# Graph layer with routed experts: a merged opening, a re-shared block loop, and scatters issued ahead of gathers

## The diff under test

In the first pass the scatter of the tile three back is issued ahead of each gather instead of behind it. In the opening, the high and low halves of the rank prefix stand on different partitions of one tile, so that two matmuls per block replace three; the first four blocks' ranks are issued earlier on TensorE; row statistics, their aggregation and the tile tables stand between the rank blocks on VectorE; h is written in pieces of eight blocks; some loads change order, and the first group of one-hots is issued ahead of the load of the weights. In the block loop the PSUM copy into ST[:, 1] moves from VectorE to ScalarE, ScalarE's square root for r_std goes to the end of the turn, and the router's weights are transposed inside the pipeline's start.

```diff
 # GpSimd, first pass
                         gather(u, EDGE, edge, D, edges_in[u])
-                        gather(u, SRC, h_dram, 0, got[u])
                         if u >= 3:
                             send(u - 3, loads)
+                        gather(u, SRC, h_dram, 0, got[u])
                     for u in range(UNROLL - 3, UNROLL):
                         send(u, loads)
...
 # ScalarE, opening
-            a.dma_start(h_dram[0:(NBLK - 1) * P, :]...,
-                        h_sb[:, 0:(NBLK - 1) * D]).then_inc(h_out, 16)
+                if (b + 1) % H_PART == 0:
+                    b0 = b + 1 - H_PART
+                    a.wait_ge(h_rows, b + 1)
+                    a.dma_start(h_dram...[:, b0 * D:(b + 1) * D],
+                                h_sb[:, b0 * D:(b + 1) * D]).then_inc(h_out, 16)
...
-            a.wait_ge(h_out, 32)
-            ... load of w_fwd, w_back
             a.wait_ge(flag_ready, 1)
+            keyed(0)
+            a.wait_ge(h_out, 64)
+            ... load of w_fwd, w_back
-            with a.Fori(0, W_GROUP) as k:
+            with a.Fori(1, W_GROUP) as k:
                 keyed(k)
...
 # ScalarE, block loop, turn(i)
+                if has(i, 1):
+                    a.wait_ge(sT_ready[1], i + 1)
+                    a.activation(ST[:, 1], ps[1][:, 0:6 * P].rearrange("p (k n) -> p k n", k=6),
+                                 ACT.Copy).then_inc(st_copied[1], 1)
...
-                if has(i, 2):        # r_std: moved from ahead of the copy of ST[:, 0]
-                    ... ACT.Sqrt ... then_inc(r_std, 1)
...
+                if has(i, 2):        # to the end of the turn
+                    ... ACT.Sqrt ... then_inc(r_std, 1)
...
 # VectorE, opening
             for b in range(NBLK):
                 v.wait_ge(rank_ready, b + 1)
                 if b:
                     v.wait_ge(rank_read, b)
                 v.tensor_tensor(po, po, rank_ps[b % RPS], ALU.max).then_inc(rank_read, 1)
+                if b < 6:
+                    statistics(7 + 3 * b, 10 + 3 * b)
+                elif b == 6:
+                    aggregated()
+                elif b == 8:
+                    scales()
+                elif b == 14:
+                    tables()
...
 # VectorE, block loop
-            v.wait_ge(rows_in, 16 * 6)
-            v.wait_ge(rwT_ready, 1)
-            done(v.tensor_copy(rwT, ps[3][:, 512:512 + 2 * NX]))
...
-                if has(i, 0):
-                    v.wait_ge(sT_ready[1], i + 2)
-                    v.tensor_copy(ST[:, 1], ps[1][:, 0:6 * P]...).then_inc(st_copied[1], 1)
...
+                if i == 1:
+                    v.wait_ge(rows_in, 16 * 6)
+                if i == 4:
+                    v.wait_ge(rwT_ready, 1)
+                    v.tensor_copy(rwT, ps[3][:, 512:512 + 2 * NX]).then_inc(rwT_copied, 1)
...
 # TensorE, opening
-                nc.tensor.matmul(r_ps, pick, pre_hi[0:NBLK, 0:RC], start=False, stop=False)
-                nc.tensor.matmul(r_ps, pick, pre_lo[0:NBLK, 0:RC], start=False, stop=True)
+                    nc.tensor.matmul(r_ps, pick, parts[0:KR, 0:RC], start=False, stop=True)
...
+            ranks(0, RPS)
             pe.wait_ge(past_ready, 1)
...
+            ranks(RPS, NBLK)
 # TensorE, block loop
-            pe.wait_ge(rows_in, 16 * 6)
-            ... two transposes of router_w
-            pe.wait_ge(rwT_copied, 1)
+                if i == 3:
+                    router_turned()
+                if i == DEPTH - 1:
+                    pe.wait_ge(rwT_copied, 1)
```

More of the change, by code:

```diff
@@ L42 @@
 NONE = -1048576.0
+LO = 32
+KR = LO + (N + P - 1) // P
+H_PART = 8
 FULL = E // P
@@ L137, in gnn_ffn @@
         prefix = carve(RC)
-        pre_hi = carve(RC, BF16)
-        pre_lo = carve(RC, BF16)
+        parts = carve(RC + 1, BF16)
         row_i = low_i
@@ L154, in gnn_ffn @@
         half_b = carve(NBLK)
-        one_col = carve(2 * NBLK, BF16)
-        ident_h = carve(P, BF16)
+        one_col = carve(NBLK + KR, BF16)
+        both = carve(NBLK)
+        both_h = carve(NBLK + 1, BF16)
         ones_h = carve(P, BF16)
@@ L271, in gnn_ffn @@
         f_o_ps = [banks[5 + i][:, 0:D] for i in range(3)]
-        t_ps = banks[0][0:NBLK, 0:RC]
+        t_ps = banks[0][0:KR, 0:RC]
         tot_ps = [banks[2][:, 0:NBLK], banks[1][:, 0:NBLK]]
@@ L289, in _ @@
         def _(sp):
-            for i, k in ((FROM, src), (TO, dst)):
+            for i, k in ((TO, dst), (FROM, src)):
                 sp.dma_start(keys[0:RP, i * RC:(i + 1) * RC],
@@ L294, in _ @@
             sp.wait_ge(const_ready, 3)
-            sp.dma_start(x_sb[:, 0:(NBLK - 1) * D],
-                         x[0:(NBLK - 1) * P, :].rearrange("(p b) d -> p (b d)", p=P)).then_inc(x_in, 16)
-            sp.dma_start(x_sb[0:TAIL, (NBLK - 1) * D:], x[(NBLK - 1) * P:N, :]).then_inc(x_in, 16)
             last = (RP - 1) * RC
@@ L301, in _ @@
                          dst[last + 1:E].rearrange("(a c) -> a c", a=1)).then_inc(next_in, 16)
+            sp.dma_start(x_sb[:, 0:(NBLK - 1) * D],
+                         x[0:(NBLK - 1) * P, :].rearrange("(p b) d -> p (b d)", p=P)).then_inc(x_in, 16)
+            sp.dma_start(x_sb[0:TAIL, (NBLK - 1) * D:], x[(NBLK - 1) * P:N, :]).then_inc(x_in, 16)
             sp.wait_ge(const_ready, EMPTY_AT)
@@ L434, in _ @@
             g.memset(empty.rearrange("p (a w) -> p a w", w=SENT)[:, :, SENT - 1], NONE).then_inc(const_ready, 1)
-            g.memset(one_col[:, NBLK - 1:NBLK], 1.0).then_inc(const_ready, 1)
+            g.memset(one_col[:, NBLK - 1:NBLK + LO:LO], 1.0).then_inc(const_ready, 1)
             g.memset(ones_m[:, :], 1.0).then_inc(const_ready, 1)
@@ L485, in _ @@
             g.nop().then_inc(tables_done, 1)
-            g.wait_ge(h_out, 32)
+            g.wait_ge(h_out, 64)
             g.wait_ge(from_init, 16 * (NBLK + 1))
@@ L564, in _ @@
             a.nop().then_inc(st_copied[0], 1)
+            a.nop().then_inc(st_copied[1], 1)
             a.nop().then_inc(xT_copied, 1)
@@ L586, in _ @@
                              scale=sm(0, NBLK)[:, b:b + 1], bias=sm(2, NBLK)[:, b:b + 1]).then_inc(h_rows, 1)
+                if (b + 1) % H_PART == 0:
+                    b0 = b + 1 - H_PART
+                    a.wait_ge(h_rows, b + 1)
+                    a.dma_start(h_dram[0:(NBLK - 1) * P, :].rearrange("(p b) d -> p (b d)", p=P)[:, b0 * D:(b + 1) * D],
+                                h_sb[:, b0 * D:(b + 1) * D]).then_inc(h_out, 16)
             a.wait_ge(h_rows, NBLK)
-            a.dma_start(h_dram[0:(NBLK - 1) * P, :].rearrange("(p b) d -> p (b d)", p=P),
-                        h_sb[:, 0:(NBLK - 1) * D]).then_inc(h_out, 16)
             a.dma_start(h_dram[(NBLK - 1) * P:N, :], h_sb[0:TAIL, (NBLK - 1) * D:]).then_inc(h_out, 16)
@@ L630, in keyed @@
                     one_hot(n, u, key_blk[:, u:u + 1])
-            with a.Fori(0, W_GROUP) as k:
+            a.wait_ge(flag_ready, 1)
+            keyed(0)
+            a.wait_ge(h_out, 64)
+            wr = w_raw.rearrange("p (d o i) -> p d o i", d=2, o=2)
+            for i, w in ((TO, w_fwd), (FROM, w_back)):
+                a.dma_start(wr[:, i], w.rearrange("(o p) i -> p o i", p=P)).then_inc(w_in, 16)
+            with a.Fori(1, W_GROUP) as k:
                 keyed(k)
@@ L660, in turn @@
                     a.activation(sm(2, 1), sm(12, 2)[:, 1:2], ACT.Sqrt, bias=eps_c).then_inc(x1_std, 1)
-                if has(i, 2):
-                    b = i - 2
-                    a.wait_ge(r_stat, b + 1)
-                    a.activation(sm(0, 1), sm(13, 2)[:, 1:2], ACT.Sqrt, bias=eps_c).then_inc(r_std, 1)
                 if has(i, 0):
@@ L679, in turn @@
                     a.activation(xn_c, arena[:, bass.ds(b * SW + XN_AT, D)], ACT.Copy).then_inc(xn_staged, 1)
+                if has(i, 2):
+                    b = i - 2
+                    a.wait_ge(r_stat, b + 1)
+                    a.activation(sm(0, 1), sm(13, 2)[:, 1:2], ACT.Sqrt, bias=eps_c).then_inc(r_std, 1)
             for i in range(DEPTH):
@@ L726, in _ @@
             v.nop().then_inc(summed, RING)
-            v.nop().then_inc(st_copied[1], 1)
             v.nop().then_inc(agg_read, 1)
@@ L784, in _ @@
             v.wait_ge(const_ready, CONSTS)
-            done(v.tensor_reduce(tot_col[0:NBLK, 0:1], t_ps, AX.X, ALU.add))
+            done(v.tensor_reduce(tot_col[0:NBLK, 0:1], t_ps[0:NBLK, :], AX.X, ALU.add))
             v.tensor_scalar(diag[0:NBLK, :], ident[0:NBLK, 0:NBLK], tot_col[0:NBLK, 0:1], None,
                             ALU.mult).then_inc(tot_asked, 1)
-            done(v.tensor_copy(ident_h, ident[:, :]))
+            done(v.tensor_tensor(both[0:KR, :], ident[0:KR, 0:NBLK], ident[0:KR, LO:LO + NBLK], ALU.add))
+            done(v.tensor_copy(both_h[0:KR, 0:NBLK], both[0:KR, :]))
             done(v.tensor_copy(ones_h, ones_m[:, :]))
             v.tensor_copy(lower_h, lower[:, :]).then_inc(prefix_ready, 1)
-            v.wait_ge(x_in, 32)
-            statistics(0, 5)
             v.wait_ge(tot_ready, 2)
@@ L797, in _ @@
```

(74 more changed lines are left out.)

## What the kernel has to compute

```python
h = layernorm(x)
def messages(H, E, idx, W, b):
    Hh = H[idx]
    return concat([Hh, E, Hh + E, Hh * E], axis=1) @ W.T + b
msgs = concat([messages(h, edge, src, W_fwd, b_fwd), messages(h, edge, dst, W_back, b_back)])
agg  = segment_sum(msgs, concat([dst, src])) / max(count, 1)
g    = layernorm(leaky_relu(agg, 0.01) + h) * gamma + beta
x1   = x + g
xn   = layernorm(x1)
e    = argmax(xn @ router_w.T + router_b)           # one of 32 experts per row
out  = x1 + relu(relu(xn @ W1[e] + b1[e]) @ W2[e] + b2[e])
```

## The kernel as it stood

| | us |
|---|---|
| median of 3 runs | 2213.19 (2211.0 to 2214.06) |
| profiled execution, own time | 2207.79 |
| its span | 2206.0 |
| first gather issued on GpSimd | 92.25 |
| TensorE busy | 1657.4 (75%) |
| VectorE busy | 1522.3 (69%) |
| GpSimd busy | 1385.9 (63%) |
| ScalarE busy | 1178.9 (53%) |

### Its profile

How to read it: one execution, slowest core, us unless ns; L and a number is a source line. 1 busy time by engine, 2 the same in 40 slices (tenths; PEclk the granted TensorE clock), 3 DMA queues, 4 the chain that set the end, 5 groups by cost and what they waited for, 6 DMA issues and landing times.

```text
span 2206.0 us, 39017 instructions
## 1 busy us (share of the span) xinstructions
PE 1657.4 (75%) x5334; PEld 974.9 (44%) x5334; DVE 1522.3 (69%) x3303; ACT 1178.9 (53%) x3433; POOL 1385.9 (63%) x1447
## 2 busy tenths in 40 slices
PE   4566666766666666666667899999999998888267
PEld 1233332333333333333333455555555546777167
DVE  6453565655666655655656899999999985777546
ACT  6464655656566656556566655555555543333034
POOL 3275777777777777777777577777777750000256
PEclk6588988889888888899888999999999998999589
DMA  6559655555555555555555566667666671015043
GB/s 190 177 154 223 174 148 157 149 151 156 147 153 149 156 153 155 152 153 154 154 154 159 160 204 199 204 205 195 203 197 205 206 161 45 29 37 94 34 135 86
DMA packets 294571, 337.39 MB, mean 153 GB/s; under 512 B 112856, under 2 KB 249196, under 8 KB 294155
## 3 DMA queue, kind: packets, MB, share of 16 engines
q0 software_dynamic: 66288, 176.71, 26.4%
q1 hardware_dynamic: 220322, 147.59, 25.1%
q10 hardware_dynamic: 7926, 12.72, 2.1%
HBM read 257.06 MB, written 84.04 MB: 155 GB/s over the span
## 4 chain that ended last, share of the span: by engine, by line
PE 32%; issue 23%; POOL 21%; DMA 10%; DVE 9%; ACT 1%; DVEq 1%; POOLq 1%; SPq 1%; ACTq 0%
PE ps L1239 16%; POOL X L490 11%; PE ps L1240 8%; POOL rows_by_src L499 8%; DMA X<-h_rows,X 3%; DMA rows_by_src<-X,slot_to 2%; DMA X<-to_table 2%; PE ps L1264 1%; PE ps L1322 1%; PE ps L1333 1%; POOL rows_by_expert L549 1%; PE ps L1341 1%; DVE X L1009 1%; DMA arena<-in_dst_dram 1%; DVE arena L960 1%
## 5 line engine op out<-in xcount | busy, mean ns | idle before, releaser
L1239 PE MATMUL ps<-X,PROH 128*128 128x512 f32 x1760 | 1018.6, 663 | 415.2 <-DVE PROH L931 414.0
L490 POOL DMA_INDIRECT X<-h_rows,X x880 | 847.1, 963 | 353.8 <-issue 214.5
L946 DVE TENSOR_TENSOR arena<-arena,ps 128x769 f32 x880 | 835.4, 949 | 27.1 <-PE ps L1240 25.6
L612 ACT ACTIVATE PROH<-dist,ones_m 128x128 f32<-128x128 f32 x880 | 353.4, 402 | 587.8 <-PE ps L1240 555.7
L931 DVE TENSOR_TENSOR PROH<-X 128x256 f32<-128x256 f32 x880 | 376.2, 428 | 396.9 <-DMA X<-h_rows,X 296.9
L1239 PEld LDWEIGHTS ps<-X,PROH 128*128 128x128 f32 x1760 | 344.7, 208 | 553.9 <-DVE PROH L931 507.5
L1240 PEld LDWEIGHTS ps<-PROH 128*128 128x128 f32 x1760 | 360.3, 205 | 478.5 <-issue 478.5
L1240 PE MATMUL ps<-PROH 128*128 128x257 f32 x1760 | 561.9, 403 | 0.0
L499 POOL DMA_INDIRECT rows_by_src<-X,slot_to x416 | 421.6, 1014 | 143.3 <-issue 119.8
L609 ACT ACTIVATE dist<-iota_f,key_blk 128x128 f32<-128x128 f32 x440 | 176.6, 401 | 14.4
L609 ACT ACTIVATE dist<-iota_f,X 128x128 f32<-128x128 f32 x440 | 170.7, 388 | 0.8 <-DMA X<-rows_by_src 0.8
(11 more groups left out here) (219 smaller groups left out, 972.8 us busy)
## 6 DMA issues: line engine op xcount, KB each, us to landing
X<-rows_by_src SPq DMA_DIRECT2D x440, 129.0 KB
X<-in_edge_attr_dram SPq DMA_DIRECT2D x440, 128.0 KB, 2.2
X<-h_rows,X POOLq DMA_INDIRECT x880, 3.1
rows_by_expert<-rows ACTq DMA_DIRECT2D x1, 7252.0 KB, 49.0
arena<-rows_by_expert SPq DMA_DIRECT2D x14, 518.0 KB, 4.0
X<-to_table SPq DMA_DIRECT2D x440, 3.0 KB
rows_by_src<-X,slot_to POOLq DMA_INDIRECT x416, 2.9
rows_by_src<-w_gnn SPq DMA_DIRECT2D x1, 3225.0 KB, 15.0
```

Source lines behind the costliest of these rows:

```text
L490: g.indirect_dma_start(out=Xv[:, u, at_:at_ + D], out_offset=None, in_=table_rows[:, :], in_offset=bass.IndirectOffsetOnAxis(ap=Xi[:, u, 2 ...
L612: a.activation(OHv[:, u % RING, :], dist[:, (u % 2) * P:(u % 2 + 1) * P], ACT.Relu, scale=-1.0, bias=ones_m[:, 0:1]).then_inc(oh_ready, 1)
L946: v.tensor_tensor(sums, sums, ps[u % RING][:, 0:SW], ALU.add).then_inc(summed, 1)
L1239: nc.tensor.matmul(acc[:, 0:512], OHv[:, u % RING, :], Xv[:, u, 0:2 * D], start=True, stop=True)
```

## Timing with the edit

Run time went down by 1.2%.

| | before | after |
|---|---|---|
| median, us | 2212.1 (2208.81 to 2214.06, 4 runs) | 2185.14 (2184.24 to 2189.64, 4 runs) |
| ratio | | 0.9884, 95% interval 0.9865 to 0.9902 |
| span of the profiled execution, us | 2206.0 | 2183.1 |
| VectorE busy, us | 1522.3 | 1498.9 |
| ScalarE busy, us | 1178.9 | 1203.5 |

A forecast was written before the change was run, and what follows sets the result against it. It took VectorE to bound the opening and steady block loop, TensorE next there, and GpSimd's back-to-back issue the first pass. Terms -6 -6 -18 +2 = -28 us took 2213 to 2185 us, range 2168 to 2200.

The forecast's parts named there:

- opening -6: Rank stage before the first pass: two matmuls per block instead of three, VectorE becoming the limit; 6 us gained.
- start of the block loop -6: Block loop's start: first blocks run under the router rows' load, which was waited for 5.81 us; 6 us gained.
- steady turns -18: Steady block loop: moving VectorE's 0.91 us PSUM copy to ScalarE cuts 8.66 us turns to 7.85; 0.8 x 23 = 18 us.
- first pass +2: First pass on GpSimd: exchange gains nothing; a scatter one place earlier may find its slots not ready; 2 us lost.
- The next limit: Steady block loop: once VectorE's copy moves, TensorE limits next, busy 170 of 200 us, 7.35 us per turn.
- the sum for the ranks of the node blocks: Opening's rank blocks: 1.44 us each becomes about 1.0; VectorE limits, so 6 of 9 us of matmul are gained.
- its strongest way to the other side: First pass: scatters stall about 1.3 us in all 52 groups; 68 us lost against 30 gained, 2251 us; slower 0.05.

## Looking back

### Why the sum was right and two of its terms were not

The forecast was 2185 us from four terms: opening -6, start of the block loop -6, its steady turns -18, first pass +2. The kernel took 2185.14 us. The block loop's two terms held in size; the opening was mis-sized by 10 us and the first pass by 16, with opposite signs, so that the two errors came to 5 us together. That the sum met the median so closely is luck.

**Main cause.** The kernel is faster because the block loop is 25.5 us shorter (252.6 to 227.0 us). The largest part is the PSUM copy that went from VectorE to ScalarE: with that copy alone put back, the turn went from 7.43 to 8.34 us, the loop from 227.0 to 240.9 us, and the kernel took 2202.94 us. The next part is the start: the router's rows are no longer waited for ahead of the first turn, and the first two turns take 11.3 us where they took 19.8. This part is read from the traces and was not tried alone.

**Steady turns, forecast 0.8 us for each of 23, 18 us in all.** From the third turn on the loop gained 17.0 us, but not by 0.8 us a turn. Turns 3 to 7 gained 0.4 us together (34.8 to 34.4): TensorE was busy for 34.4 of their 34.8 us already in the kernel before, and nothing done to VectorE could shorten them. Turns 8 to 22 gained 15.9 us, 1.06 each (from a median of 8.66, which is what the forecast had read from one pair of rows, to 7.43 and not 7.85). Turns 23 and 24 gave 1.9 us back: they took 8.62 and 10.31 us because SyncE was still issuing the experts' weights when their rows were wanted. So too many turns were counted, and too little for each, and the two nearly made up for each other. The next limit was named rightly: TensorE shows no idle time in 94 us of the new loop.

That VectorE's copy was the larger part, and that the later place of ScalarE's square root does nothing once the copy is gone, is shown: with the square root back at its old place the turn stayed at 7.43 us. The copy took 0.95 us on VectorE and takes 0.79 to 0.81 us on ScalarE. The Trainium skill, on the page "VectorE: DVE Perf Modes", section "The TRN2 errata — SBUF-src ops pay a fixed extra latency per instruction", gives 120 + FD cycles at 0.96 GHz and 172 + FD cycles at 1.2 GHz for copies out of PSUM; an estimate from them for 768 elements is 0.93 and 0.78 us, and by that the trace agrees.

The copy alone does not make up the whole of turns 8 to 22. With it put back they took 124.6 us, still 3.3 less than the 127.9 before, and inside those turns the two kernels differ only by the square root's place. In the kernel before, one VectorE operation of the turn (a scalar_tensor_tensor of 128 x 256) took 0.42 us in the 7 turns, of turns 3 to 22, in which GpSimd's addition did not run beside it, and 0.71 in the mean, up to 0.98, in the 13 in which it did. With the copy put back it never met that addition and took 0.42 us throughout. That is 3.7 us, and another operation that met the addition there instead took some 1 us of it back (12 times 0.57 us and not 0.47). This is the likely reason for the 3.3 us; the square root's place was not tried alone with the copy on VectorE.

**Start of the loop, forecast 6 us.** It was the 5.81 us of the rows' transfer; 8.5 us were measured in the first two turns, since the time from the end of the second pass to that transfer's issue went with it.

**Opening, forecast 6 us, measured 16.4.** The step that failed is the sum for the ranks of the node blocks, "VectorE becomes the limit there, and of the 21 x 0.44 = 9 us of matmul I count 6 us as gained". VectorE did become the limit for the greater part, but the work that moved was counted only where it went to, and not where it left: the statistics and aggregates that now stand between the rank blocks had stood ahead of them on the chain (36.40 to 43.77 us). The loop's start moved from 44.90 to 35.08 us, 9.8 us, which the sum left out. Some 8 of these are that work and the scaling behind it; the rest is that the steps ahead ended at 34.6 us and not 36.4. The loop that took the work in was 2.3 us shorter, not longer. The other 4.3 us lie between the issue of the table's write and the first gather (15.15 to 10.89 us), the same as the fall of that write's transfer from 10.82 to 6.56 us. Before, the two loads of the weights were issued 1.1 us ahead of it; now they come 24 us behind it. That these shared the DMA engines is the likely reason; it was not tried alone.

**First pass, forecast +2 us, measured +17.8.** The mechanism was in the forecast, as its strongest way to the other side: a scatter issued one place earlier may find its slots not ready, and GpSimd, which issues in order, then holds the gather behind it too. But it was priced as 52 stalled groups (68 us) or next to nothing (2 us). It struck in some eight groups: the two behind the weights' transposes, where the longest wait grew from 7.2 to 9.9 us, and the five with VectorE's 3.26 us memset, about 1.3 us each, with one more, whose cause the traces do not show. In the other 42 the order made next to no difference, 20.72 to 20.76 us in the mean, since GpSimd issues without a break there. The exchange itself is the cause: with it taken out of the changed kernel alone, the pass took 1101.6 us and the kernel 2172.72; put alone into the kernel before, it made that 12 us slower (ratio 1.0055, 1.0034 to 1.0075), with a pass of 1115.9 us. Of the 17.8 us some 14 belong to the order by these two runs (1115.8 or 1115.9 less 1101.6); 3 us more stay with the groups behind the weights' transposes. There the 7.25 MB of padding rows, which ScalarE's queue writes at the same time, took 49.0 us to land in the kernel before, 52.4 with the order put back and 55.0 in the changed kernel; whether that is the reason for the rest was not tried.

So of the three parts of the change the exchange of scatter and gather was the costly one. All the gain came from the merged opening and the block loop, and the exchange took back most of what the opening gave: without it the kernel took 2172.72 us.

### What to carry to other kernels

Where an engine issues in order without a break, as GpSimd does here, think twice before a conditional issue goes ahead of an unconditional one: it changed nothing in most groups and lengthened the waits in the few whose producer is late, so count those groups and price one place (1.3 us here) for each. When work moves from ahead of a loop to inside it, credit the loop's earlier start first, and then ask how much of the moved work the loop can hide. A copy can go to any engine with room only until the next engine is full: look for that one before the gain is sized, and count only the turns in which it is not the limit already (15 of 24 here, and not 23).

### What the runs showed of the hardware

An indirect gather of 128 rows holds GpSimd for 0.95 us and a scatter for 1.02, in the median of the changed kernel, and the next starts 0.30 us later. But where the trace has a gather's landing, the rows came 2.7 to 8.7 us after its start, 3.1 in the median, and latest while the 7.25 MB of padding rows were being written. The Trainium skill's page "Perfetto Trace Analysis", section "DMA Instruction — SWDGE (GPSIMD)", says that such an instruction ends in the profile when its descriptors are written, not when the data has moved; by that these traces agree. Read a busy GpSimd row here as the price of issuing alone.

Issuing can also be dear on SyncE: the loads of the experts' weights held its queue from 1962.8 to 1979 us, one of them for 6.30 us, and the row load behind them was held for 5.62 us, where one takes 0.34 otherwise.

A VectorE operation can be stretched by what GpSimd computes beside it: the same scalar_tensor_tensor of 128 x 256 took 0.42 us alone and up to 0.98 us beside GpSimd's addition of 128 x 256. How far it is stretched varies from turn to turn.
